# A linear-attention layer gated by a quantized FFN: attention moved first, and fc1 computed by seven Strassen products

## What was changed

The attention now runs first and the output projections' results are stored to DRAM. The FFN comes last, in two halves of 1,024 tokens, 16 steps each; a step takes 256 hidden columns. In fc1 the weights, the input and the result are cut in two along each dimension, and one level of Strassen's scheme (Winograd's form) computes seven half-size products of 4 row tiles each in place of eight; VectorE and ScalarE sum the seven results. The operands of these products are sums and differences of quarters, split into bf16 pairs after the summing. For the weights this is done once, two items of 1,024 columns in each attention unit (dequantized on VectorE, summed on GpSimd, cast on ScalarE, remainder on GpSimd), and the results go to DRAM. For the input it is done in 8 units beside the output projections. Of the token input each unit is loaded, normalized, summed, cast and, for the second half of the tokens, stored. The input of the attention is split straight from the transposed rows. The SiLU gate of the first half of the tokens is computed during the second half.

The core of the diff:

```diff
+PR = [(0, 0), (1, 1), (4, 4), (3, 3), (5, 5), (6, 2), (2, 6)]
+
+YQ = [(0, 0), (1, 1), (0, 1), (1, 0)]
+
+PLAST = [None, 0, 1, 4, 3, 5, 6]
...
-            def y_mm(n):
-                fb, tb = divmod(n, 4)
-                w = 2 * FW_O[fb % 2]
-                for ft in range(2):
-                    yi = 2 * n + ft
-                    if yi >= 2:
-                        tensor.wait_ge(yac, yi - 1)
-                    if tb == 0:
-                        tensor.wait_ge(dlo, 4 * fb + 2)
-                    for kt in range(8):
-                        if fb == 0:
-                            tensor.wait_ge(nfr[kt % 2], 4 * tb + kt // 2 + 1)
-                        a = w + 256 * kt + 128 * ft
-                        inst = mm3(bank(yi % 2), WB[:, a:a + 128],
-                                   WB[:, a + 2048:a + 2048 + 128],
-                                   hi_t(XB, tb, kt), lo_t(XB, tb, kt),
-                                   start=(kt == 0), stop=(kt == 7))
-                    inst.then_inc(ymm, 1)
-
...
+            def load_prep(hu):
+                if hu >= 2:
+                    sync.wait_ge(plo, hu - 1)
+                I = [HI, WI][hu % 2]
+                o = PD_O[hu % 2]
+                sync.dma_start(out=I[:, o:o + 1024], in_=fq[hu]).then_inc(pql[hu % 2], 16)
+                sync.dma_start(out=pd(hu, 1024, 1024),
+                               in_=fs[hu:hu + 1, :].partition_broadcast(P)
+                               ).then_inc(pql[hu % 2], 16)
+
+            def keep_prep(hu):
+                sync.wait_ge(plo, hu + 1)
+                if hu % 2 == 0:
+                    sync.dma_start(out=w1_sc[hu // 2], in_=po(hu, 0, 3584)
+                                   ).then_inc(pst[0], 16)
+                else:
+                    sync.dma_start(out=w2_sc[hu // 2], in_=po(hu, 0, 2048)
+                                   ).then_inc(pst[1], 16)
...
+                for hu in PREP[u]:
+                    load_prep(hu)
+                    keep_prep(hu - 2)
...
+            def load_h(n):
+                H, k = divmod(n, 4)
+                if k == 0:
+                    if H == 0:
+                        sync.wait_ge(plo, NPREP)
+                        sync.wait_ge(dd, NU)
+                        sync.wait_ge(st2, 48)
+                    else:
+                        sync.wait_ge(hmu, 4)
+                    for j in range(3):
+                        sync.dma_start(
+                            out=rw(XR_O + 1024 * j, 1024),
+                            in_=st_sc[j:j + 1, 1024 * H:1024 * H + 1024]
+                            .partition_broadcast(P)).then_inc(hrl, 16)
+                if n == 0:
+                    sync.wait_ge(kd, NU)
+                elif n == 1:
+                    sync.wait_ge(vd, 64)
+                    sync.wait_ge(wlo, NCH)
+                else:
+                    sync.wait_ge(hlo, n - 1)
+                d = XD_O[n % 2]
+                src = xt.rearrange("(j k r) t -> k r j t", j=2, k=4)[k]
+                t = 1024 * H
+                sync.dma_start(out=rw(d + 512, 1024).rearrange("r (j t) -> r j t", j=2),
+                               in_=src[:, :, t:t + 512]).then_inc(hxl[n % 2], 16)
+                sync.dma_start(out=rw(d, 3072).rearrange("r (j w) -> r j w", j=2)[:, :, 0:512],
+                               in_=src[:, :, t + 512:t + 1024]).then_inc(hxl[n % 2], 16)
+
+            def keep_2x(n):
+                H, k = divmod(n, 4)
+                sync.wait_ge(h2x, n + 1)
+                sync.dma_start(out=r_sc[H, k], in_=rw(XD_O[n % 2] + 2048, 2048)
+                               ).then_inc(h2s, 16)
+
+            load_h(0)
+            load_h(1)
+            keep_2x(0)
+            for n in range(8):
+                if n + 1 < 8:
+                    keep_2x(n + 1)
+                if n >= 4:
+                    sync.wait_ge(hlo, n + 1)
+                    sync.dma_start(out=h_sc[n - 4], in_=XB[:, 0:7168]).then_inc(hos, 16)
+                if n + 2 < 8:
...
+            def p_sums(hu):
+
+                gpsimd.wait_ge(pdq, hu + 1)
+                gpsimd.tensor_tensor(pd(hu, 1024, 256), pd(hu, 0, 256), pd(hu, 768, 256), ALU.add)
+                gpsimd.tensor_tensor(pd(hu, 1536, 256), pd(hu, 256, 256), pd(hu, 0, 256),
+                                     ALU.subtract)
+                gpsimd.drain()
+                gpsimd.tensor_tensor(pd(hu, 1280, 256), pd(hu, 1024, 256), pd(hu, 256, 256),
+                                     ALU.subtract)
+                gpsimd.drain()
+                gpsimd.tensor_tensor(pd(hu, 1792, 256), pd(hu, 512, 256), pd(hu, 1280, 256),
+                                     ALU.subtract).then_inc(psm, 1)
+
+            def p_lo(hu):
+                gpsimd.wait_ge(phi, hu + 1)
+                o, n = [(256, 1792), (0, 1024)][hu % 2]
+                gpsimd.tensor_tensor(po(hu, n, n), pd(hu, o, n), po(hu, 0, n),
+                                     ALU.subtract).then_inc(plo, 1)
...
+            def h_sub(n):
+                d = XD_O[n % 2]
+                gpsimd.wait_ge(hxl[n % 2], 32 * (n // 2 + 1))
+                gpsimd.wait_ge(hrl, 48 * (n // 4 + 1))
+                a = rw(d + 512, 1024).rearrange("r (j t) -> r j t", j=2)
+                b = rw(d, 3072).rearrange("r (j w) -> r j w", j=2)[:, :, 0:512]
+                for j, t in ((0, a), (1, b)):
+                    m = rw(XR_O + 512 * j, 512).unsqueeze(1).broadcast_to([P, 2, TB])
+                    gpsimd.tensor_tensor(t, t, m, ALU.subtract).then_inc(hsb, 1)
...
+            def h_lo(n):
+                gpsimd.wait_ge(hhi, n + 1)
+                gpsimd.tensor_tensor(h_op(n, 1), rw(XD_O[n % 2] + 512, 3584), h_op(n, 0),
+                                     ALU.subtract).then_inc(hlo, 1)
...
+            def p_dequant(hu):
+                vector.wait_ge(pql[hu % 2], 32 * (hu // 2 + 1))
+                I = [HI, WI][hu % 2]
+                o = PD_O[hu % 2]
+                vector.scalar_tensor_tensor(pd(hu, 0, 1024), I[:, o:o + 1024], -128.0,
+                                            pd(hu, 1024, 1024), ALU.add, ALU.mult
+                                            ).then_inc(pdq, 1)
...
+            def h_unit(n):
+
+
+                k = n % 4
+                d = XD_O[n % 2]
+                a = rw(d + 512, 1024).rearrange("r (j t) -> r j t", j=2)
+                b = rw(d, 3072).rearrange("r (j w) -> r j w", j=2)[:, :, 0:512]
+                for j, t in ((0, a), (1, b)):
+                    vector.wait_ge(hsb, 2 * n + j + 1)
+                    m = rw(XR_O + 1024 + 512 * j, 512).unsqueeze(1).broadcast_to([P, 2, TB])
+                    inst = vector.scalar_tensor_tensor(
+                        rw(d + 2048 + 1024 * j, 1024).rearrange("r (j t) -> r j t", j=2),
+                        t, 2.0, m, ALU.mult, ALU.mult)
+                    if j == 1:
+                        inst.then_inc(h2x, 1)
+                vector.drain()
+                for j, t in ((0, a), (1, b)):
+                    m = rw(XR_O + 2048 + 512 * j, 512).unsqueeze(1).broadcast_to([P, 2, TB])
+                    inst = vector.tensor_tensor(t, t, m, ALU.mult)
+                    if j == 1:
+                        inst.then_inc(hmu, 1)
+                vector.drain()
+                for j in range(2):
+                    kt = k + 4 * j
+                    h = rw(d + 1024 * j, 1024)
+                    vector.tensor_scalar(h, h, gs[:, kt:kt + 1], bs[:, kt:kt + 1],
+                                         ALU.mult, ALU.add)
+                vector.drain()
+                vector.wait_ge(h2s, 16 * (n + 1))
+                vector.tensor_tensor(rw(d + 2048, 512), rw(d, 512), rw(d + 512, 512),
+                                     ALU.subtract)
+                vector.tensor_tensor(rw(d + 3072, 512), rw(d + 1536, 512), rw(d, 512),
+                                     ALU.subtract)
+                vector.drain()
+                vector.tensor_tensor(rw(d + 2560, 512), rw(d + 1536, 512), rw(d + 2048, 512),
+                                     ALU.subtract)
+                vector.drain()
+                vector.tensor_tensor(rw(d + 3584, 512), rw(d + 1024, 512), rw(d + 2560, 512),
+                                     ALU.subtract).then_inc(htm, 1)
...
+            def p_hi(hu):
+                if hu % 2 == 0:
+                    scalar.wait_ge(psm, hu // 2 + 1)
+                else:
+                    scalar.wait_ge(pdq, hu + 1)
+                if hu >= 2:
+                    scalar.wait_ge(pst[hu % 2], 16 * (hu // 2))
+                o, n = [(256, 1792), (0, 1024)][hu % 2]
+                scalar.copy(po(hu, 0, n), pd(hu, o, n)).then_inc(phi, 1)
...
+                for hu in PREP[u - 1]:
+                    p_hi(hu)
...
+            for i in range(1, 32):
+                wo_out(i)
+                s_keep(i - 1)
+                if i >= 4 and i % 3 == 1 and (i - 4) // 3 < 8:
+                    h_hi((i - 4) // 3)
+            s_keep(31)
...
```

(214 more changed lines are left out.)

664 lines of the change are left out of this document (328 added, 336 removed).

## The program it belongs to

```python
xn = layernorm(x)                                   # x: 8 x 2048 x 1024
q, k, v = xn @ Wq.T, xn @ Wk.T, xn @ Wv.T           # 16 heads of 64
qf, kf = softplus(q) + 1e-6, softplus(k) + 1e-6
# causal linear attention: kv and z are running sums over the tokens
num_t = qf_t @ kv_t;  den_t = qf_t . z_t + 1e-6
s = (num / den) @ Wo.T
h  = layernorm(xn) * gamma + beta
w1 = (fc1_q - 128) * fc1_scales                     # 1024 x 4096, groups of 128 rows
w2 = (fc2_q - 128) * fc2_scales                     # 4096 x 1024
z  = silu(h @ w1 + fc1_bias) @ w2 + fc2_bias
g  = silu(xn + 0.5 * z)
out = x + s * g
```

## Baseline

| what | before |
|---|---|
| time, median of 3 runs | 2325.09 us (2324.04 to 2325.82) |
| the profiled execution, its time and span | 2324.12 us, 2322.6 us |
| TensorE (PE) busy | 2244.2 us (97%) |
| VectorE (DVE) busy | 890.3 us (38%) |
| ScalarE (ACT) busy | 464.9 us (20%) |
| GpSimd (POOL) busy | 302.3 us (13%) |
| HBM read, written | 135.49 MB, 32.52 MB |
| TensorE busy in the first 210 us | 145.23 us |
| TensorE busy from 800 to 1500 us | 698.17 us |

### One profiled run, no edit

The page is one execution under the profiler, slowest core; times in us unless marked ns, Lnnn a source line. Parts: engine busy times, 40 slices in busy tenths (PEclk is TensorE's granted clock), DMA queues, the critical chain, the costliest instruction groups (busy, mean ns, idle before and its releaser), DMA issues.

```text
span 2322.6 us, 31848 instructions; the slowest of 8 cores (2313.0 to 2322.6 us)
## 1 busy us (share of the span) xinstructions
PE 2244.2 (97%) x12112; PEld 1188.9 (51%) x12112; DVE 890.3 (38%) x1553; ACT 464.9 (20%) x704; POOL 302.3 (13%) x166
## 2 busy tenths in 40 slices
PE   3879999999999999999999999999999999999998
PEld 2434444444444444444444445766766766775444
DVE  6834444444444443444434332233233233234111
ACT  2312211112111221112211111222222212222210
POOL 2111111110111111111111110000001001011222
PEclk9989999999999999999999999999999999999999
DMA  7033332222333223322222154011001001016552
GB/s 239 19 33 96 72 70 62 67 67 72 73 73 82 57 71 73 82 73 58 70 64 55 37 159 168 10 43 36 10 33 51 10 33 51 29 44 188 163 153 84
DMA packets 62036, 170.08 MB, mean 73 GB/s; under 512 B 6336, under 2 KB 6592, under 8 KB 61888
## 3 DMA queue, kind: packets, MB, share of 16 engines
q1 hardware_dynamic: 57632, 159.63, 25.6%
q10 hardware_dynamic: 4160, 8.39, 1.0%
q0 software_dynamic: 96, 0.02, 0.1%
HBM read 135.49 MB, written 32.52 MB: 72 GB/s over the span
## 4 chain that ended last, share of the span: by engine, by line
PE 90%; DVE 3%; DMA 2%; ACT 1%; issue 1%; DVEq 1%; SPq 0%; POOL 0%; ACTq 0%; POOLq 0%
PE PS L926 27%; PE PS L928 27%; PE PS L927 27%; PE PS L1026 3%; PE PS L1033 2%; DMA RW<-s 2%; PE PS L990 2%; PE PS L1010 1%; PE PS L998 1%; DVE RH L531 1%; DMA mask<-maskw 1%; DVE RH L608 1%; DVE RH L614 1%; ACT RH L823 0%; ACT RH L821 0%
## 5 line engine op out<-in xcount | busy, mean ns | idle before, releaser
L926 PE MATMUL PS<-RX,RW 128*128 128x512 bf16 x1792 | 681.5, 380 | 0.1
L927 PE MATMUL PS<-RX,RW 128*128 128x512 bf16 x1792 | 681.2, 380 | 0.0
L928 PE MATMUL PS<-RX,RW 128*128 128x512 bf16 x1792 | 681.0, 380 | 0.1
L926 PE MATMUL PS<-RW 128*128 128x512 bf16 x1024 | 390.3, 381 | 22.0 <-DVE RH L568 22.0
L928 PE MATMUL PS<-RW 128*128 128x512 bf16 x1024 | 390.3, 381 | 0.0
L927 PE MATMUL PS<-RW 128*128 128x512 bf16 x1024 | 390.3, 381 | 0.0
L571 DVE TENSOR_TENSOR RH<-PS,RH 128x512 f32<-128x512 f32 x480 | 316.0, 686 | 123.5 <-PE PS L928 113.4
L559 DVE TENSOR_TENSOR RW<-RW 128x512 bf16<-128x512 f32 x128 | 89.1, 698 | 558.7 <-ACT RW L801 554.3
L928 PEld LDWEIGHTS PS<-RX,RW 128*128 128x128 bf16 x1792 | 175.7, 98 | 212.8 <-issue 2.4
L926 PEld LDWEIGHTS PS<-RX,RW 128*128 128x128 bf16 x1792 | 175.9, 98 | 199.3 <-issue 3.1
L927 PEld LDWEIGHTS PS<-RX,RW 128*128 128x128 bf16 x1792 | 175.8, 98 | 198.5 <-issue 2.2
(11 more groups left out here) (82 smaller groups left out, 1527.7 us busy)
## 6 DMA issues: line engine op xcount, KB each, us to landing
RW<-s SPq DMA_DIRECT2D x64, 512.0 KB, 6.7
RW<-fc1q SPq DMA_DIRECT2D x32, 512.0 KB, 5.5
RW<-fc2q SPq DMA_DIRECT2D x32, 512.0 KB, 5.4
RW<-xt SPq DMA_DIRECT2D x16, 512.0 KB, 7.0
xn_sc<-RW SPq DMA_DIRECT2D x16, 512.0 KB, 3.7
RX<-xn_sc SPq DMA_DIRECT2D x4, 2048.0 KB, 10.4
z_sc<-RH ACTq DMA_DIRECT2D x4, 2048.0 KB, 8.4
o_sc<-RH SPq DMA_DIRECT2D x28, 256.0 KB, 2.0
```

The costliest lines, as they stand in the source:

```text
L926: tensor.matmul(out, lh, rh_, start=start, stop=False)
L927: tensor.matmul(out, lh, rl, start=False, stop=False)
L928: return tensor.matmul(out, ll, rh_, start=False, stop=stop)
```

## Timing with the edit

Change in run time: +9.6%.

| | before | after |
|---|---|---|
| time, median of 4 runs | 2325.04 us (2324.04 to 2325.82) | 2546.4 us (2543.47 to 2552.6) |
| ratio, with its 95% interval | | 1.0956 [1.0935, 1.0977] |
| span of the profiled execution | 2322.6 us | 2541.9 us |
| granted clock, mean of that core | 0.988 | 0.927 |

The kernel became slower by 221 us. A few executions of these kernels took some per cent longer, with a lower granted clock on one die; times and ratios here are of the others. The page after the change: the span, and of part 1 the engines' busy time with its share and number of instructions; of part 5 and part 6 the lines that answer to those shown of before.

A forecast was written before the change was run, and what follows sets the result against it. The prediction took TensorE to bound the FFN of the kernel before. Its terms, -83 (fc1 products) + 55 (units' loop) + 35 (boundary) + 8 (tail and start), sum to +15 us: 2340 us, range 2285 to 2390.

The forecast's parts named there:

- The direction: Whole kernel: slower than before, by 15 us; chances: slower 0.53, within 0.2% 0.10, faster 0.37.
- The units' loop: Attention units without V: FFN operand preparation loops in 20 to 22 us against 17.2; 16 units lose about 3.5 each, 55 us.
- load term: Attention units' preparation loop: a pair of half-megabyte loads lands in 6.7 us, with 0.9 MB of stores queued between them.
- The start: Start of the kernel, taken together with its tail: some 8 us more.
- The boundary: Before the first fc1 weight loads: eight FFN input units, about 190 us, against 155 us of output projections; 35 us idle.
- Fewer products in fc1: FFN's fc1: one product in eight left out, 128 groups of 0.647 us, 83 us removed.
- The way to the other side: Attention units: loads land early, units keep 17 us, only boundary and tail are lost, about 2285 us; chance of faster 0.37.

## Review

### Why the prediction was wrong, and where it was right

The direction was right and the size was not: 2340 us were forecast, 15 more than before, in a range of 2285 to 2390; 2546.4 were measured, 221 more.

**The main cause.** The preparation of the FFN weights paces the attention units without V projections. There are 32 attention units, counted from 0; 17 of them have no V projections, all behind unit 2. With the preparation left out, but for four items of 64, units 1 to 31 take 740.3 us in place of 904.1: 164 us of the 219 between the two profiled spans. The mechanism is a loop through the two reused input buffers: load, dequantize, masks, minimum, softplus, cast, remainder, next load. VectorE waits for the second load in program order, so masks and states come late, and TensorE waits for the states. With the same work and bytes in four buffers, and the loads issued a unit earlier, units 11 to 14 and 19 to 22 fall from 24.4 to 17.8 us each (17.3 before the change), and the kernel from 2546.4 to 2478.4 us. That shows the loop for these eight and for unit 6, 60 of the 167 us that the 17 units lost. Units 27 to 31 (40 us) were not tested with more buffers, and units 3 to 5 (60 us) gained little from them.

Point by point:

- **The units' loop.** The prediction named this loop and that it would delay masks and states; that was right. The step that failed is its size, "16 units lose about 3.5 us each: 55 us": the 17 units without V lost 166.7 us. The loop was put at 20 to 22 us; units took 24.4 us in the eight middle ones and 25.4 in the last five, and a cycle read in the trace takes 26.8. Its load term was too small: the second load, queued behind a store of 0.9 MB, landed in 10.5 us at the median, where the estimate started from a pair that lands in 6.7. And the sum had no term for the clock. Of the 166.7 us some 107 are TensorE's idle time, and 60 are the same products taking longer, 349.0 us busy in place of 289.1, at a granted clock of 0.74 to 0.84 where it was 0.98 to 1.00. In the unit read closely TensorE idles for 9.1 us; then the granted clock is 0.50 (1.2 GHz) from 548.5 to 557 us and 1.00 (2.4 GHz) from 558.
- **Unit 5.** Nothing in the sum stood for it: 53.6 us in place of 17.5, 36 us of the 166.7 (on the eight cores 53.6 to 70.6). Just before, GpSimd issues the transfer of the token statistics to rows, three transfers of 8 KB, one number at a time. Two of the loads issued from 270 to 296 us and that transfer, by the trace's view of the DMA (size of each, median us to landing):

```profile
RH<-fq SPq DMA_DIRECT2D x1, 512.0 KB, 32.0
RH<-fs SPq DMA_DIRECT2D x1, 512.0 KB, 35.3
st_sc<-SR POOLq DMA_DIRECT2D x3, 8.0 KB
```

  In that window the DMA moves 26 GB/s, and the loads land in 32 and 35 us where 5.2 and 6.5 are usual. With the weight preparation left out, unit 5 is back at 17.5 us, since it then waits for no load. In that kernel the statistics are transferred at 176 us, and the store that comes next, at 201 us on core 0, is slow too:

```profile
o_sc<-RH SPq DMA_DIRECT2D x1, 256.0 KB, 24.6
```

  The stores of the same size that follow on that core land in 2.0 to 2.2 us. So the slow landings follow the statistics' transfer with and without the preparation's traffic; a kernel without that transfer was not run.
- **The start.** "The tail and the start cost some 8 us more" failed. Units 1 and 2 take 107.9 us in place of 56.8, and 111.8 with the preparation left out, so the preparation is not the reason. Of the 51.1 us more, 20.2 are TensorE's work (77.0 us busy in place of 56.8): 56 of the 128 transposes of token tiles now stand in these two units, and the kernel before did all of them ahead of unit 0. The other 30.9 are idle time, where there was none. The longest wait, 18.1 us in unit 1, is for the states: row statistics and normalization of a later token block stand on VectorE between the minimum of q and the states. A kernel with the statistics elsewhere was not run. As an estimate, the start and all else outside units 3 to 31 and the output projections cost 62 us where 8 were forecast: 51.1 of units 1 and 2, and the rest of the kernel 72.4 us shorter where the products left out are worth 83.
- **The boundary.** 35 us of idle time were forecast beside the output projections: eight input units in about 190 us against 155 us of projections. The stretch grew by 71.7 us, to 232.9; TensorE idles 63.9 us in it, where it idled 5.9 before, and its products take 13.8 us longer at a granted clock of 0.86. The eight units took 212.5 us from the issue of the first token load to the end of the last remainder. The term that was too small is again the load: 7 us were put in, and the 16 token loads landed in 11.2 us at the median. Another 20 us, which the sum left out, pass until the first fc1 product, 14.1 of them TensorE's wait for its weights. The chain of loads and remainders was the right place, by the trace: TensorE waits 48.9 us for ScalarE's copies of finished projections, which stand behind the cast of an input unit in program order; that cast waits for VectorE, VectorE for GpSimd's subtraction (77.4 us), and GpSimd for the token loads (65.5 us). Of this only the order of the queue was tested: three token loads issued ahead of a store give back 13.6 us of the stretch. Cutting GpSimd's long instruction, which does block VectorE, into seven pieces gave nothing: 236.1 as against 232.9 us, with a remainder that took 10.2 us in place of 7.4.
- **Fewer products in fc1.** 83 us were forecast for one product in eight left out; all that is neither unit 1 to 31 nor output projection came out 72.4 us shorter, with the start and the new tail in it. A matmul of the steady FFN costs 0.216 us before and after, so the price of this term was right.
- **The way to the other side.** The prediction's strongest other way was that the loads come early enough for the units to keep their 17 us, which would give 2285 us. The units do keep them when the loads come early: 17.8 us in the eight that had four buffers. But 2285 us would not have followed: with the preparation left out the kernel still took 2393.4 us, because of the first units and the output projections.

### What to carry to other kernels

Background work put into a stage must be held against the shortest unit of that stage, and as a loop: load, use, release and next load of the same buffer, with every in-order wait that the loop passes through. Here a two-buffer loop of 24 to 27 us paced units of 17, while the same work with four buffers and the loads a unit ahead cost half a microsecond a unit (17.8 as against 17.3) in the eight units that had them. Give idle time of TensorE a second price: here 60 of the 167 us that the units lost were not idle at all but the same products at a lower granted clock. Price a load by where it stands in the queue, behind which stores, not by how it lands alone; and a wait that an engine visibly suffers need not be the one that sets the end.

### What the hardware showed that was not expected

VectorE instructions with two SBUF inputs can be held up by a whole GpSimd instruction: an operation that takes 1.2 us alone took up to 8.0 us beside GpSimd's remainder of 3,584 columns, which takes 7.0 to 8.0. Both in the kernel after, timeline: start, length (the two operations of the first line are joined), engine, line.

```profile
1114.23 11.20 DVE L832 SCALAR_TENSOR_TENSOR RW<-RW 128x1024 f32<-128x1024 f32 x2 [4.17 <-POOL RW L610]
...
1116.38 7.96 POOL L619 TENSOR_TENSOR RH<-RW,RH 128x3584 bf16<-128x3584 f32 x1
```

The second of the two joined operations runs from 1117.43 to 1125.43 us and ends 1.1 us after GpSimd's. The Trainium skill, "SBUF — State Buffer", section "Who interferes with whom", says that a VectorE instruction with two SBUF inputs contends with a GpSimd instruction that reads SBUF, and calls the pair of ports that they share an exclusive lock. The traces agree: the longest of these VectorE operations came down with the length of the GpSimd instruction, from 8.0 us beside 3,584 columns to 3.4 us beside pieces of 512. GpSimd paid for it: in seven pieces its remainder took 10.2 us on average, in place of 7.4.

Three transfers of 8 KB, made of single numbers, came with landing times of 32 to 35 us for half-megabyte loads issued 15 us after the last of them, which are 5.2 and 6.5 us at the median over the kernel. With the weight preparation left out, a 256 KB store issued 22 us after the last of them took 24.6 us, and the later ones 2.0 to 2.2.
